# Second normalisation on GpSimd, earlier x1 rows and h2 turns, another expert order and no closing drain, in a one-core attention and mixture-of-experts block

## The chip, the cores and the metric

One core of one Trainium2 chip runs the whole program. The metric is the device time in microseconds (us). PE is the matrix engine (TensorE), DVE is VectorE, ACT is ScalarE, POOL is GpSimd and SP is SyncE, which here only issues DMAs.

## The reference

The input `x` is 2048 tokens of 512 features (4 x 512 x 512). Two blocks follow each other, each with a layer normalisation in front and a residual sum behind:

```
x = x + xattn_ffn(layernorm(x), token_ids)     # 4 experts, the expert is chosen by token id
x = x + moe_ffn(layernorm(x))                  # shared MLP (J = 1408) + 8 routed experts (I = 352),
                                               # top 2 of 8, capacity 640 rows for each expert
expert(h) = (silu(h @ Wg) * (h @ Wu)) @ Wd
```

In the first block Wg, Wu and Wd are the same 512 x 512 context matrix of the expert, so one matrix serves three times. All of it is fp32. The kernel gets that precision from PE by splitting each operand in a high and a low part and adding three products (low x high, high x low, high x high).

## The kernel before, in words

Every engine has its own instruction stream, written out by hand, and semaphores tie them together. DVE, ACT, POOL and PE take their instructions strictly in the order of the program, so the order in each stream is the schedule. There are three stages.

**Stage 1, the token-id experts (to about 150 us).** Tokens are sorted by expert into GT = 19 tiles of 128 rows. `pe_step(i)` does two groups of 12 matmuls of 512 columns for each tile (`by_ctx`, L1242: `z_of` and `y_of`) and two transposes (`turn`, L1232). POOL gathers the rows of x eight tiles ahead (`gather`, L439), computes two inverse roots for each tile (`root1`, `root2`, L454 and L456) and stores the result of each tile in DRAM (`scatter`, L447). DVE has the most work: for each tile it adds the residual (`x1_of`, L859), copies one column of token numbers (L860), takes the statistics of two tiles (`stats`, L819 and L821), makes the first normalisation (`norm_x`, L831) and the second one (`norm_x1`, L853), multiplies (`times_u`, L844) and splits off low parts (`copy_lo`, L739). Each row that `scatter` stores holds x1, the token number and h2 (the normalised x1). POOL's loop is `gather(i+8)`, `root2(i)`, `root1(i+4)`, `scatter(i)`. DVE's `dve_rest(i)` makes `norm_x1(i)` last.

**Stage 2, the shared MLP (about 150 to 530 us).** h2 comes back from DRAM in four blocks of four tiles (`load_h2`, L355), each of four DMAs with pieces of 512 bytes. DVE transposes each of the 16 tiles (`turn_h2(u)`, L865), ACT copies the high part (`hi_h2(u)`), DVE makes the low part (`lo_h2(u)`). `TURNS` = 10: `turn_h2(u)` stands in stage 1's step u + 10. The residual x1 comes back as well (`load_x1(b)`, L360) into the tile `acc`, to which DVE adds every product (`add_down`, L946). The work is cut in NJ = 11 column chunks times four row blocks; n = j * 4 + b counts them. For each n PE does `gate_block`, `up_block` (12 matmuls each, L1306) and the `down_block` (12, L1337) of n - 1. `dve_block` for n multiplies (L981), does `add_down` for n - 1, makes the low part of the activation and, for the first n, has turns and low parts of h2 hung in by `h2_early`, `h2_middle` and `h2_late`; `turns_of(n)` hangs ACT's `hi_h2` in. From n = 1 to 4 DVE waits for `load_x1(n - 1)` ahead of its `add_down`. The order on SP is

```
load_h2(0); load_h2(1); hold(s_tt, BT); load_h2(2); hold(s_x1, GT); load_h2(3)
load_x1(0); hold(s_tt, 2 * BT); load_x1(1); hold(s_tt, 3 * BT); load_x1(2); load_x1(3)
```

**Stage 3, eight routed experts (about 530 us to the end).** Each expert has CT = 5 row tiles of 128, in two halves (tiles 0 and 1, tiles 2 to 4), and six units: unit u is half u // 3 and column chunk u % 3 (`up_unit`, L1419). `down_unit(e, t)` (L1432, nine matmuls) gives a row tile. DVE weights it and adds it to the rows read back from the output (`weighted`, L1150), and POOL stores it in the output (`store_out`, L518). The rows of the next expert may be read (`gather_out`, L510) only once those of the last one are all stored, since two experts can hold the same token. `gather_out` first copies two index columns (L506, L507), which the loop over the experts needs, and then issues five gathers and waits for all five. `load_g(e + 2)` (L499) loads the input rows two experts ahead. PE's order in an expert is unit 0, down 2 of the expert before, unit 1, down 3, unit 2, down 4, unit 3, down 0, unit 4, down 1, unit 5.

**The end.** After expert 7, PE does for tiles 2, 3 and 4 first the parts of two chunks and then the third chunk of each (27 matmuls in all), DVE weights the three tiles, and POOL stores them and waits until they have landed. The program's block then closes (recorded at L98): the engines meet, and POOL runs a DRAIN instruction before it lets the others go.

Of the kernel before, what the change touches and what calls it, by code (L numbers as in the profile page):

```python
# [53 lines left out]
def turns_of(n):  # L54

    return (((), (9, 10)), ((11,), ()), ((12, 13), (14, 15)))[n] if isinstance(n, int) and n < 3 else ((), ())


def routed_block_program(nc, x, ids, ctx_w, router, w_ug, w_dn, sh_ug, sh_dn, out):
# [38 lines left out]
    with ExitStack() as ctx:  # L98
# [76 lines left out]

        def is_first(j, b):

            return isinstance(j, int) and (j, b) == (0, 0)
# [63 lines left out]
        o_idx = sb("o_idx", [P, CT], I32)  # L242
        p_idx = sb("p_idx", [P, CT], I32)
# [17 lines left out]
        s_idx = sem("index_column_staged")  # L261
# [38 lines left out]
        block = ctx.enter_context(nc.Block())  # L300
# [3 lines left out]
        def _(sp):  # L304
# [53 lines left out]
            def load_x1(b):  # L358

                sp.dma_start(acc[:, b * BT:(b + 1) * BT, :],  # L360
                             xh_rows[b * N:(b + 1) * N, 0:D].rearrange("(r p) d -> p r d", p=P)).then_inc(s_yin[b], 16)
# [34 lines left out]
            with sp.Fori(1, E) as e:  # L396
                for c in range(NC):
                    load_expert(e, c)


        @block.gpsimd
        def _(pool):
# [39 lines left out]

            def scatter(k):
# [32 lines left out]
            for i in range(GT):  # L476
# [3 lines left out]
                if i + 4 < GT:  # L480
                    root1(i + 4)
                scatter(i)
# [10 lines left out]
            def load_g(e, tiles):  # L493

                for t in tiles:
                    if isinstance(e, int) and e == 0:
                        pool.wait_ge(s_gst[t], 64 * E)
                    hold(s_t3, (e - 1) * CT + t + 1)
                    pool.dma_start(g_in[:, t, 0:D], g_rows.rearrange("(e t) p d -> e t p d", e=E)[e, t]  # L499
                                   ).then_inc(s_gin[t], 16)  # L500

            def gather_out(e):

                hold(s_put, 16 * CT * e)
                staged = e * 2 + 2
                pool.tensor_copy(o_idx[:, :], get2[:, bass.ds(e * CT, CT)]).then_inc(s_idx, 1)  # L506
                pool.tensor_copy(p_idx[:, :], put2[:, bass.ds(e * CT, CT)]).then_inc(s_idx, 1)  # L507
                hold(s_idx, staged)
                for t in range(CT):
                    pool.indirect_dma_start(out_new[:, t], None, of,  # L510
                                            bass.IndirectOffsetOnAxis(ap=o_idx[:, t:t + 1], axis=0),
                                            bounds_check=T - 1, oob_is_err=False).then_inc(s_oin[t], 16)
                for t in range(CT):
                    hold(s_oin[t], 16 * (e + 1))

            def store_out(e, t):
                hold(s_y3, e * CT + t + 1)
                pool.indirect_dma_start(of, bass.IndirectOffsetOnAxis(ap=p_idx[:, t:t + 1], axis=0),  # L518
                                        out_new[:, t], None, bounds_check=T - 1, oob_is_err=False).then_inc(s_put, 16)

            def store_block(b):

                for t in range(b * BT, (b + 1) * BT):
                    pool.wait_ge(s_add, NBLK * BT - NT + t + 1)
                    pool.indirect_dma_start(of, bass.IndirectOffsetOnAxis(ap=tok_i[:, t:t + 1], axis=0),
                                            acc[:, t], None, bounds_check=T - 1, oob_is_err=False).then_inc(s_out, 16)

            def pool_expert(e, first, ahead, last):
                if not first:
# [7 lines left out]
                if ahead:  # L537
# [21 lines left out]
            pool_expert(0, True, True, False)  # L559
            with pool.Fori(1, E - 2) as e:  # L560
                pool_expert(e, False, True, False)
            pool_expert(E - 2, False, False, False)
            pool_expert(E - 1, False, False, True)
            for t in range(HALF[1][0], CT):
                store_out(E - 1, t)
            pool.wait_ge(s_put, 16 * SLOTS)
# [3 lines left out]
        def _(act):  # L570
# [24 lines left out]
            def act_step(i):  # L595
# [16 lines left out]
            hi_h2(GT - 3 - TURNS)  # L612
            act_step(GT - 1)
            hi_h2(GT - 2 - TURNS)
# [47 lines left out]
            hi_h2(GT - 1 - TURNS)  # L662
# [66 lines left out]
        def _(dve):  # L729
# [121 lines left out]
            def norm_x1(k):  # L851
# [633 lines left out]
```

## Time and profile before

| | us |
|---|---|
| three runs, median (lowest to highest) | 803.04 (801.46 to 805.02) |
| the profiled execution's own time | 802.97 |
| its span, first to last instruction | 801.1 |
| PE busy | 767.2 (96%) |
| DVE busy | 512.5 (64%) |
| ACT busy | 227.6 (28%) |
| POOL busy | 256.0 (32%) |
| mean granted clock of PE | 0.988 of full speed |

The profile gives busy times, the chain of work that ended last, who waited for whom, and the instructions in order of time. A timeline row reads: start, duration, engine, line, operation, output <- inputs, shapes, count, and in brackets the idle time before it and what ended that. In a row of the stretches each engine's busy time is followed by its number of instructions. POOL's busy time leaves out waits and the DRAIN.

### The profile page before, as it was taken

To read this page: it belongs to the slowest core of one execution; us is meant where nothing else is said; L and a number is where in the kernel's file an instruction comes from. 1 tells how busy PE (TensorE), PEld (TensorE's weight loads), DVE (VectorE), ACT (ScalarE), POOL (GpSimd) and SP (SyncE) were. 2 spreads that over 40 slices of the span, in tenths; PEclk is the share of its full clock that TensorE was granted. 3 is DMA by queue.
4 is the path that set the end of the run, shared out by engine and by line. 5 is a ranking of instruction groups with operands and counts; after the bars stand their busy time and mean duration, and the time that the engine had idled before them with its cause. 6 is when DMAs were issued, how large, how long until landed. Compare 5 with 4: busy or idle time off the path is not lost.

```text
span 801.1 us, 12991 instructions
## 1 busy us (share of the span) xinstructions
PE 767.2 (96%) x3884; PEld 654.3 (82%) x3885; DVE 512.5 (64%) x940; ACT 227.6 (28%) x422; POOL 256.0 (32%) x341
## 2 busy tenths in 40 slices
PE   6899999979999999999999999999989999999992
PEld 6688888757788888888888888899979999999992
DVE  7788899774365876745455454877566665765621
ACT  4222333322122321212212212434333343443310
POOL 2555543200062000243443000275243454344241
PEclk9999999989999999999999999999999999999997
DMA  8332653390101101198997110368375664754321
GB/s 285 113 123 93 172 145 116 93 284 1 39 4 45 40 0 41 45 247 236 251 254 204 39 39 0 125 229 266 112 221 158 191 199 140 240 153 159 119 82 47
DMA packets 99119, 107.17 MB, mean 134 GB/s; under 512 B 20398, under 2 KB 76718, under 8 KB 99088
## 3 DMA queue, kind: packets, MB, share of 16 engines
q0 software_dynamic: 18896, 57.72, 22.6%
q1 hardware_dynamic: 80192, 49.07, 21.8%
q8 instruction: 15, 0.25, 0.1%
q14 instruction: 16, 0.13, 0.0%
HBM read 75.16 MB, written 35.28 MB: 138 GB/s over the span
## 4 chain that ended last, share of the span: by engine, by line
PE 89%; DMA 3%; DVE 3%; issue 2%; POOL 1%; ACT 0%; SPq 0%; DVEq 0%; POOLq 0%; ACTq 0%
PE ps L1306 28%; PE ps L1419 19%; PE ps L1337 14%; PE ps L1242 13%; PE ps L1432 10%; PE ps L1232 2%; PE ps L1215 1%; DMA acc<-xh_rows 1%; PE ps L1348 1%; DMA acc<-out_x,o_idx 1%; DMA acc<-in_ctx 1%; DVE acc L946 1%; DMA out_x<-acc,p_idx 1%; PE ps L1364 0%; POOL acc L439 0%
## 5 line engine op out<-in xcount | busy, mean ns | idle before, releaser
L1306 PE MATMUL ps<-area_b,area_a 128*128 128x512 f32 x1032 | 243.9, 392 | 5.1 <-ACT area_b L573 4.1
L1306 PEld LDWEIGHTS ps<-area_b,area_a 128*128 128x128 f32 x1032 | 194.5, 189 | 47.2 <-ACT area_b L573 4.5
L1419 PE MATMUL ps<-area_a 128*128 (+5 forms) x1152 | 175.7, 309 | 3.0 <-DVE gated L1140 2.3
L1419 PEld LDWEIGHTS ps<-area_a 128*128 128x128 f32 (+1 forms) x1152 | 169.2, 180 | 10.0 <-issue 3.8
L1337 PE MATMUL ps<-area_a 128*128 128x512 f32 x528 | 127.1, 389 | 2.1 <-DVE area_a L739 2.1
L1337 PEld LDWEIGHTS ps<-area_a 128*128 128x128 f32 x528 | 99.0, 188 | 23.4 <-issue 2.5
L946 DVE TENSOR_TENSOR acc<-acc,ps 128x512 f32<-128x512 f32 x176 | 115.0, 683 | 4.4 <-DMA acc<-xh_rows 4.4
L1242 PE MATMUL ps<-area_a,area_b 128*128 x456 | 114.7, 400 | 1.0 <-ACT area_b L573 1.0
L981 DVE TENSOR_TENSOR gated<-gated,ps 128x512 f32<-128x512 f32 x44 | 30.2, 687 | 119.0 <-PE ps L1306 119.0
L1242 PEld LDWEIGHTS ps<-area_a,area_b 128*128 128x128 f32 x456 | 82.8, 188 | 18.5 <-issue 1.9
L1432 PE MATMUL ps<-area_b 128*128 (+2 forms) x360 | 89.9, 395 | 0.0
L489 POOL DMA_INDIRECT rows<-xh_rows,pos x40 | 41.8, 1046 | 136.9 <-DVE ve L1092 85.8
L1432 PEld LDWEIGHTS ps<-area_b 128*128 128x128 f32 (+1 forms) x360 | 66.3, 189 | 12.3
L518 POOL DMA_INDIRECT out_x<-acc,p_idx x40 | 41.4, 1034 | 88.6 <-DVE acc L1150 76.6
L644 ACT ACTIVATE gated<-ps 128x512 f32<-128x512 f32 x44 | 26.3, 598 | 145.9 <-PE ps L1306 145.9
L739 DVE TENSOR_TENSOR area_a<-raw_u,area_a 128x512 fp32r<-128x512 f32 (+1 forms) x68 | 43.1, 661 | 24.0 <-ACT area_a L573 23.2
L573 ACT ACTIVATE area_a<-gated 128x512 fp32r<-128x512 f32 x44 | 27.8, 633 | 99.9 <-DVE gated L981 98.9
L573 ACT ACTIVATE area_b<-gated 128x256 fp32r<-128x256 f32 (+3 forms) x48 | 22.6, 471 | 102.4 <-DVE gated L1140 100.8
L1140 DVE TENSOR_TENSOR gated<-gated,ps 128x256 f32<-128x256 f32 (+3 forms) x48 | 23.0, 480 | 43.5 <-PE ps L1419 43.3
L573 ACT ACTIVATE area_b<-ps 128x512 fp32r<-128x512 f32 x54 | 31.4, 596 | 56.7 <-PE ps L1232 49.2
L510 POOL DMA_INDIRECT acc<-out_x,o_idx x40 | 41.1, 1026 | 17.1 <-issue 9.9
L1150 DVE SCALAR_TENSOR_TENSOR acc<-ps,slot_w,acc 128x512 f32<-128x512 f32 x40 | 29.9, 750 | 25.3 <-DMA acc<-out_x,o_idx 13.0
(162 smaller groups left out, 680.2 us busy)
## 6 DMA issues: line engine op xcount, KB each, us to landing
g_rows<-rows SPq DMA_DIRECT2D x160, 64.0 KB
rows<-g_rows POOLq DMA_DIRECT2D x40, 256.0 KB, 4.7
raw_u<-in_L_ffn_w_up_gate SPq DMA_DIRECT2D x32, 256.0 KB
raw_u<-n_L_ffn_shared_w_up_gate SPq DMA_DIRECT2D x22, 256.0 KB
acc<-in_ctx SPq DMA_DIRECT2D x4, 1024.0 KB, 8.9
acc<-xh_rows SPq DMA_DIRECT2D x4, 1024.0 KB, 12.1
raw_d<-in_L_ffn_w_down SPq DMA_DIRECT2D x16, 256.0 KB
acc<-xh_rows SPq DMA_DIRECT2D x12, 256.0 KB, 4.8
```

Of the source, the lines that this page charges most:

```text
L489: pool.indirect_dma_start(g_in[:, t], None, half_rows, bass.IndirectOffsetOnAxis(ap=pos2[:, w:w + 1], axis=0), bounds_check=2 * T - 1, oob ...
L510: pool.indirect_dma_start(out_new[:, t], None, of, bass.IndirectOffsetOnAxis(ap=o_idx[:, t:t + 1], axis=0), bounds_check=T - 1, oob_is_err ...
L518: pool.indirect_dma_start(of, bass.IndirectOffsetOnAxis(ap=p_idx[:, t:t + 1], axis=0), out_new[:, t], None, bounds_check=T - 1, oob_is_err ...
L573: act.activation(dst, src, ACT.Copy).then_inc(signal, 1)
L739: dve.tensor_tensor(dst, src, hi.bitcast(F32), ALU.subtract).then_inc(signal, 1)
L946: dve.tensor_tensor(y, y, ps[:, 2 + t, :], ALU.add).then_inc(s_add, 1)
L981: dve.tensor_tensor(gated[:, b % 2], gated[:, b % 2], ps[:, 1, :], ALU.mult).then_inc(s_mul, 1)
L1242: mm = pe.matmul(ps[:, bank, :], lhs[:, a, k, :], area_a[:, bass.ds(e * (2 * KD * D) + (b * KD + k) * D, D)], start=(n == 0), stop=(n == 3 ...
L1306: mm = pe.matmul(ps[:, g, :], weights[:, g, w, k, :], h2_t[:, b, m, k, :], start=(i == 0), stop=(i == 3 * KD - 1))
L1337: mm = pe.matmul(ps[:, 2 + t, :], a2_t[:, b % 2, a, t * P:(t + 1) * P], sh_d[:, w, :], start=(i == 0), stop=(i == 2))
L1419: mm = pe.matmul(ps[0:m, g, 0:n], up_w[:, c, g, w, k, 0:m], g_t[:, e % 2, a, k, t0 * P:t1 * P], start=(i == 0), stop=(i == 3 * KD - 1))
L1432: mm = pe.matmul(ps[:, 2 + t % 4, :], a3_t[0:CH[c], c, a, t * P:(t + 1) * P], dn_w[0:CH[c], e % 2, c, w, :], start=(a == LO and c == 0), s ...
```

## The change

- DVE no longer makes the second normalisation and the token column; POOL does both in `norm_x1(k)`, between `root1(i + 4)` and `scatter(i)`.
- `load_x1(0)` goes ahead of the wait for the last x1 tile and of `load_h2(3)`. The rows of blocks 0 and 1 change places in `acc` (`home`).
- `turn_h2` 6 to 11 and their high and low parts go several places earlier on DVE and ACT.
- In an expert, PE does down 2 and down 3 of the expert before right after unit 0 and down 4 after unit 1, DVE's `weighted` follows, and `down_unit` waits for less.
- POOL's loop over the experts is written out, so the index copies are gone; `load_g` of tiles 0 to 2 goes ahead of the wait for the gathered rows.
- At the end, PE finishes tile 2 ahead of tile 4's first part.
- The block closes without POOL's DRAIN; SP waits for the last stores in POOL's place.

```diff
-    return (((), (9, 10)), ((11,), ()), ((12, 13), (14, 15)))[n] if isinstance(n, int) and n < 3 else ((), ())
+    return (((), ()), ((), ()), ((12, 13), (14, 15)))[n] if isinstance(n, int) and n < 3 else ((), ())
...
+        def home(b):
+            return slice((4, 0, 8, 12)[b], (4, 0, 8, 12)[b] + BT)
...
-        block = ctx.enter_context(nc.Block())
+        block = ctx.enter_context(nc.Block(no_gpsimd_drain=True))
...
             load_h2(2)
+            hold(s_tt, 2 * BT)
+            load_x1(0)
             hold(s_x1, GT)
             load_h2(3)
-            load_x1(0)
-            hold(s_tt, 2 * BT)
             load_x1(1)
...
+            sp.wait_ge(s_put, 16 * SLOTS)
...
+            def norm_x1(k):
+                pool.tensor_copy(xh[:, k % 4, D:D + 1], put1_f[:, k:k + 1]).then_inc(s_tok, 1)
+                pool.wait_ge(s_rs2, k + 1)
+                pool.tensor_scalar(h2(k % 4), x1(k % 4).rearrange("p (k q i) -> p k q i", q=4, k=KD), mv2[:, 0:1],
+                                   rstd2[:, 0:1], ALU.subtract, ALU.mult).then_inc(s_h2, 1)
...
+                norm_x1(i)
                 scatter(i)
...
             def gather_out(e):
-                hold(s_put, 16 * CT * e)
-                staged = e * 2 + 2
-                pool.tensor_copy(o_idx[:, :], get2[:, bass.ds(e * CT, CT)]).then_inc(s_idx, 1)
-                pool.tensor_copy(p_idx[:, :], put2[:, bass.ds(e * CT, CT)]).then_inc(s_idx, 1)
-                hold(s_idx, staged)
+                after(pool, s_put, 16 * CT * e)
...
-                for t in range(CT):
-                    hold(s_oin[t], 16 * (e + 1))
...
                 gather_out(e)
-                if ahead:
+                if e + 2 < E:
                     load_g(e + 2, (0, 1, 2))
+                for t in range(CT):
+                    pool.wait_ge(s_oin[t], 16 * (e + 1))
...
-                if inside(i, TURNS + 2, GT - 1):
+                if TURNS + 2 <= i < GT - 2:
                     hi_h2(i - TURNS - 2)
+                if i == GT - 2:
+                    hi_h2(5)
+                    hi_h2(6)
...
-            hi_h2(GT - 3 - TURNS)
+            hi_h2(7)
+            hi_h2(8)
             act_step(GT - 1)
-            hi_h2(GT - 2 - TURNS)
+            hi_h2(9)
+            hi_h2(10)
...
-            def norm_x1(k):
-                dve.wait_ge(s_rs2, k + 1)
-                dve.tensor_scalar(h2(k % 4), x1(k % 4), mv2[:, 0:1], rstd2[:, 0:1],
-                                  ALU.subtract, ALU.mult).then_inc(s_h2, 1)
...
-                dve.tensor_copy(xh[:, k % 4, D:D + 1], put1_f[:, k:k + 1]).then_inc(s_tok, 1)
...
                     stats_x1(i)
+                if i == GT - 3:
+                    lo_h2(5)
+                    turn_h2(7)
...
+                if i == GT - 3:
+                    lo_h2(6)
+                    turn_h2(8)
...
+                if i == GT - 4:
+                    turn_h2(6)
...
                 if isinstance(n, int) and n == 0:
-                    lo_h2(9)
-                    turn_h2(10)
+                    lo_h2(10)
+                    lo_h2(11)
...
             stats_x1(GT - 2)
-            lo_h2(6)
-            turn_h2(7)
-            norm_x1(GT - 2)
+            lo_h2(7)
+            turn_h2(9)
             lo_a1(GT - 1)
-            lo_h2(7)
-            turn_h2(8)
+            lo_h2(8)
+            turn_h2(10)
+            lo_h2(9)
+            turn_h2(11)
             x1_of(GT - 1)
             lo_up_shared(0, 0)
             stats_x1(GT - 1)
             lo_up_shared(0, 1)
-            norm_x1(GT - 1)
-            lo_h2(8)
-            turn_h2(9)
...
             def down_unit(e, t):
-                after(pe, s_y3, e * CT + t - (t > 0))
+                after(pe, s_y3, e * CT + (t == 4))
...
-                    if u < 3 and not first:
-                        down_unit(e - 1, 2 + u)
+                    if u == 0 and not first:
+                        down_unit(e - 1, 2)
+                        down_unit(e - 1, 3)
+                    if u == 1 and not first:
+                        down_unit(e - 1, 4)
...
+            early_down(2)
+            early_down(3)
+            late_down(2)
+            early_down(4)
+            late_down(3)
+            late_down(4)
```

## Rows read from the trace of the kernel before

**Rows 1.** Busy time of each engine in stretches, PE's granted clock, DMA share, GB/s
```profile
120.00:140.00 20.00, 20.00 (x101) 16.46 (x100) 18.53 (x40) 7.10 (x14) 6.92 (x14) 1.00 0.37 114
138.70:174.80 36.10, 31.39 (x137) 24.57 (x135) 26.83 (x50) 11.35 (x20) 6.36 (x10) 1.00 0.67 196
174.80:181.60 6.80, 4.27 (x9) 2.99 (x10) 4.55 (x8) 1.60 (x3) 0.00 (x0) 0.50 0.52 121
...
580.00:600.00 20.00, 16.99 (x102) 14.87 (x101) 12.96 (x23) 7.07 (x16) 9.97 (x13) 1.00 0.73 226
```
**Rows 2.** Block close, line 98: durations in ns, first and last start
```profile
L98 POOLq DRAIN  x1: 9056/9056/9056, 791.8 to 791.8; - x1
```
**Rows 3.** Timeline of the end
```profile
785.41 2.12 DVE L1150 SCALAR_TENSOR_TENSOR acc<-ps,slot_w,acc 128x512 f32<-128x512 f32 x3 [3.04 <-PE ps L1432]
...
786.96 0.97 POOL L518 DMA_INDIRECT out_x<-acc,p_idx  x1 [5.25 <-DVE acc L1150]
...
789.52 0.97 POOL L518 DMA_INDIRECT out_x<-acc,p_idx  x1 [0.30 <-issue]
```
**Rows 4.** Timeline from expert 0 to expert 1
```profile
570.64 0.75 DVE L1150 SCALAR_TENSOR_TENSOR acc<-ps,slot_w,acc 128x512 f32<-128x512 f32 x1 [0.80 <-PE ps L1432]
...
576.74 0.71 POOL L506 COPY o_idx<-get 128x5 int32 x1 [3.37 <-DMA out_x<-acc,p_idx]
...
579.09 1.07 POOL L510 DMA_INDIRECT acc<-out_x,o_idx  x1 [1.03 <-issue]
...
584.83 0.75 DVE L1150 SCALAR_TENSOR_TENSOR acc<-ps,slot_w,acc 128x512 f32<-128x512 f32 x1 [6.22 <-DMA acc<-out_x,o_idx]
...
586.80 2.29 PE L1419 MATMUL ps<-area_a 128*96 x12 [1.63 <-DVE gated L1140]
```
**Rows 5.** Timeline from stage 1 to stage 2
```profile
150.56 0.69 DVE L859 TENSOR_TENSOR rows<-acc,ps 128x512 f32<-128x512 f32 x1 [1.04 <-PE ps L1242]
...
152.66 0.66 DVE L739 TENSOR_TENSOR area_a<-raw_u,area_a 128x512 fp32r<-128x512 f32 x1
152.84 0.53 POOL L454 TENSOR_SCALAR ve<-mv 128x1 f32<-128x1 f32 x1 [3.27 <-DVE mv L821]
...
154.06 0.55 DVE L853 TENSOR_SCALAR rows<-rows,mv,rstd 128x512 f32<-128x512 f32 x1 [0.74 <-POOL rstd L456]
...
155.46 1.03 POOL L447 DMA_INDIRECT xh_rows<-rows,put  x1 [1.44 <-DVE rows L853]
...
167.27 1.28 DVE L946 TENSOR_TENSOR acc<-acc,ps 128x512 f32<-128x512 f32 x2 [4.42 <-DMA acc<-xh_rows]
...
176.86 2.08 PE L1306 MATMUL ps<-area_b,area_a 128*128 128x512 f32 x4 [4.07 <-ACT area_b L573]
...
179.41 5.86 PE L1306 MATMUL ps<-area_b,area_a 128*128 128x512 f32 x20 [0.47 <-DVE area_b L739]
```
**Rows 6.** The chain that ended last, in order of time: start, us, what
```profile
159.66 7.59 DMA acc<-xh_rows
...
237.60 5.44 PE ps L1306 x24
...
565.61 2.79 PE ps L1419 x24
```
**Rows 7.** Timeline over one tile of stage 1, POOL's and one of DVE
```profile
62.69 1.04 POOL L439 DMA_INDIRECT acc<-in_x,get  x1 [0.37 <-issue]
64.05 0.19 POOL L454 TENSOR_SCALAR ve<-mv 128x1 f32<-128x1 f32 x1 [0.32 <-DVE mv L821]
...
65.26 0.55 POOL L456 TENSOR_TENSOR rstd<-ve,expo 128x1 f32<-128x1 f32 x1
...
68.30 0.67 DVE L831 TENSOR_SCALAR rows<-acc,mv,rstd 128x512 f32<-128x512 f32 x1
...
69.12 1.04 POOL L439 DMA_INDIRECT acc<-in_x,get  x1 [0.38 <-issue]
```
**Rows 8.** Another POOL operation, by line and shape: count, busy us, mean ns, idle
```profile
L418 POOL TENSOR_SCALAR_AFFINE_SELECT ident<-ident 128x128 f32<-128x128 f32 x1 | 0.3, 294 | 0.2 <-POOL restart L416 0.2
```

More of the change, by code:

```diff
@@ L174, in g_turned, with acc_tile @@
             return g_t[:, e % 2, part, :, t * P:(t + 1) * P].rearrange("p k (j i) -> p k j i", j=4)
+        def home(b):
+            return slice((4, 0, 8, 12)[b], (4, 0, 8, 12)[b] + BT)
+        def acc_tile(u):
+            return acc[:, home(u // BT)][:, u % BT]
         def is_first(j, b):
@@ L525, in store_block, with pool_expert @@
                     pool.indirect_dma_start(of, bass.IndirectOffsetOnAxis(ap=tok_i[:, t:t + 1], axis=0),
-                                            acc[:, t], None, bounds_check=T - 1, oob_is_err=False).then_inc(s_out, 16)
-            def pool_expert(e, first, ahead, last):
-                if not first:
+                                            acc_tile(t), None, bounds_check=T - 1, oob_is_err=False).then_inc(s_out, 16)
+            def pool_expert(e):
+                if e > 0:
                     for t in range(HALF[1][0], CT):
@@ L532, in pool_expert @@
                 gather_out(e)
-                if ahead:
+                if e + 2 < E:
                     load_g(e + 2, (0, 1, 2))
+                for t in range(CT):
+                    pool.wait_ge(s_oin[t], 16 * (e + 1))
                 for t in range(*HALF[0]):
                     store_out(e, t)
-                if ahead:
+                if e + 2 < E:
                     load_g(e + 2, (3, 4))
@@ L558, in _ @@
             pool.wait_ge(s_out, 16 * NT)
[L559 to L563, printed above, removed]
+            for e in range(E):
+                pool_expert(e)
             for t in range(HALF[1][0], CT):
                 store_out(E - 1, t)
-            pool.wait_ge(s_put, 16 * SLOTS)
         @block.scalar
@@ L661, in _ @@
             hi_up_shared(0, 1)
-            hi_h2(GT - 1 - TURNS)
+            hi_h2(11)
             for j in range(ROUTING):
@@ L944, in add_down @@
                 after(dve, s_dn, (j * NB + b) * BT + t + 1)
-                y = acc[:, b * BT + t, :]
+                y = acc_tile(b * BT + t)
                 dve.tensor_tensor(y, y, ps[:, 2 + t, :], ALU.add).then_inc(s_add, 1)
             def h2_early(n):
-                if isinstance(n, int) and n == 1:
-                    lo_h2(11)
                 if isinstance(n, int) and n == 2:
@@ L958, in h2_middle @@
                 if isinstance(n, int) and n == 0:
-                    lo_h2(9)
-                    turn_h2(10)
+                    lo_h2(10)
+                    lo_h2(11)
             def h2_late(n):
-                if isinstance(n, int) and n == 0:
-                    lo_h2(10)
-                    turn_h2(11)
                 if isinstance(n, int) and n == 1:
@@ L1170, in dve_expert @@
                     dve_unit(e, u)
+                    if u < 3 and first:
+                        lo_expert_down(0, u)
+                    if u == 0 and not first:
+                        weighted(e - 1, 2)
+                        weighted(e - 1, 3)
+                    if u == 1 and not first:
+                        weighted(e - 1, 4)
                     if u < 3:
-                        if first:
-                            lo_expert_down(0, u)
-                        else:
-                            weighted(e - 1, 2 + u)
                         if not last:
@@ L1448, in pe_expert @@
                     up_unit(e, u)
-                    if u < 3 and not first:
-                        down_unit(e - 1, 2 + u)
+                    if u == 0 and not first:
+                        down_unit(e - 1, 2)
+                        down_unit(e - 1, 3)
+                    if u == 1 and not first:
+                        down_unit(e - 1, 4)
                     if 3 <= u < 5:
@@ L1457, in _, with early_down, late_down @@
             pe_expert(E - 1, False, True)
-            for t in range(HALF[1][0], CT):
+            def early_down(t):
                 after(pe, s_y3, (E - 1) * CT + t - 3)
                 down_part(E - 1, t, range(NC - 1))
-            for t in range(HALF[1][0], CT):
+            def late_down(t):
                 down_part(E - 1, t, range(NC - 1, NC)).then_inc(s_d3, 1)
+            early_down(2)
[4 more added lines that the diff above has]
+            late_down(4)
 _INS = ['x', 'itok_BxS_13_99985', 'ctx_2048', 'L0_ffn_router', 'L0_ffn_w_up_gate', 'L0_ffn_w_down',
```

26 lines of the change are left out of this document (11 added, 15 removed).

## The prediction

> **What bounds the kernel now.** I read the busy times by stretch first, then the end, then the two places where PE stands still, then POOL's loop. PE is the bound nearly everywhere: from 120 to 140 us it is busy for all 20 us, with DVE at 18.5 us close behind [rows 1]. So what an edit is worth is the PE idle time that it removes, plus what lies behind PE's last matmul. The rows show three such places. At the end POOL's DRAIN takes 9.06 us in which nothing else runs [rows 2], behind three stores that POOL issues one after another [rows 3]. From 580 to 600 us PE is busy for 16.99 of 20 us, idle 3.0 [rows 1]: expert 1 waits for output rows that could be read only after expert 0's were stored [rows 4]. From 138.7 to 181.6 us PE is idle 36.10 - 31.39 = 4.7 and 6.80 - 4.27 = 2.5 us, and in the second stretch its granted clock is 0.50, the lower of its two levels (1.2 for 2.4 GHz), so 4.27 us of work cost 2.1 us more: 9.4 us in all [rows 1]. The timeline there [rows 5] and the chain [rows 6] show DVE held for 4.42 us by the rows of x1, the last four h2 turns behind that, and PE waiting 4.07 us for the high part of the last one.
>
> **The sum** is made against the profiled execution's 802.97 us (span 801.1, 1.9 around it), which agrees with the median, 803.04.
>
> **No drain: -9.1.** The DRAIN starts at 791.8, when the last store has landed, and takes 9.06 us [rows 2]. SP's wait for the same landing replaces POOL's, and nothing is queued behind it. No row shows whether work is left that the closing of the program must then wait for: between 0 and 9.06 us are gained. I take 9.1, since the span ends just behind the DRAIN and in the 2 us before it POOL issues nothing.
>
> **Order of the last matmuls: -0.6.** Tile 2 is complete after 15 of 27 matmuls, not after 21. At 5.44 / 24 = 0.227 us each [rows 6] its weighting ends 1.4 us sooner, at 784.8 for 786.16 [rows 3]. Tiles 3 and 4 are ready when they were, by 786.85 and 787.53. A store starts 0.8 us behind its rows (786.16 to 786.96) and 1.28 us behind the store before it ((789.52 - 786.96) / 2). So they start at 785.6, 787.65 and 788.93, for 789.52.
>
> **Order in an expert and no index copies: -3.0.** Down 4 moves ahead of unit 2, so its rows are weighted 24 matmuls, 2.8 us, sooner [rows 6]. From that weighting, 570.64, to the first gather, 579.09, all is serial. 2.35 us of it (576.74 to 579.09) is the copies and what follows them [rows 4]; a DMA behind a wait needs 0.8 us anyhow [rows 3], so 1.5 go. The first gathered rows are used at 584.83, and would be there 4.3 us sooner, at about 580.5. PE's first wait is 1.63 us before 586.8 and all of them are 3.0 us; with DVE free 4.3 us sooner they go. The other experts show no PE wait and gain only slack. Stores and gathers stay as many. `load_g` ahead of the gathers' wait costs nothing: it stands behind turns of an earlier unit. If the gathers land 2 us later than here, 1 us of it comes back.
>
> **x1 rows and h2 turns: -6.2.** Without the rows of x1 as a bar, what is late next is h2's last block, which cannot be loaded before the last tile is stored. The chain, step by step: x1 of the last tile at 150.56 as before. DVE has five turns and low parts of 0.60 to 0.65 us ahead of it, from 147.2 to 150.3, where it waited for PE for 1.04 us [rows 5]; this just fits. The inverse root is ready at 154.02. POOL's normalisation (below) is 0.4 us slower than DVE's with its copy ahead. Its store may meet low parts of DVE that read two SBUF tiles, which now come 2 us sooner: 0.65 us more. So h2's last block is 1.1 us late. It had landed by about 164.4: x1's block landed at 159.66 + 7.59 = 167.25 [rows 6], and its 1 MB needs 2.8 us at the 370 GB/s of that queue. That makes 165.5. From there DVE does two turns (1.3), low, turn, low, turn (2.5), the product (0.65), five operations of the block before (3.2) and two low parts (1.3): the last low part is ready at 174.5, the last high part at 171.9. PE gets there after 84 matmuls from 150.4, at 169.5. It waits 2.4 us, does four matmuls, waits 1.7 us, and has 20 left: 174.5 + 4.5 = 179.0. Before, these end at 179.41 + 5.86 = 185.27 [rows 5]. The gain is 6.2 us, of the 9.4 above. Bounds: 2.8 if the clock falls as before, 9.4 if nothing is left to wait for. The 12 DMAs of x1 and h2 are as many as before; only x1's first, 1 MB, moves to about 142 us. It goes past SP's wait for the last tile and h2's last four DMAs, in a stretch whose mean DMA share is 0.67 and mostly filled later [rows 1].
>
> **Normalisation and token copy on POOL: 0.** DVE loses 0.55 + 0.13 us for each of 19 tiles. While PE is busy for all of a stretch this gives nothing. At steps 15 and 16 it makes the room for the turns above. POOL gains both. One element per partition costs 0.19 us there [rows 7], and 128 elements of another operation cost 0.294 [rows 8]; on that slope 512 elements cost 0.19 + 4 x 0.10 = 0.6 us. Four times the whole row gives 1.18, and a lock as below adds 0.34: bounds 0.5 and 1.5. I take 0.75, near the slope, for the longer access pattern. A tile's cycle on POOL is: scatter to gather 1.3 (as for the stores above), the gather 1.04 and a gap, the two roots 1.76 (64.05 to 65.81), copy and gap 0.3, normalisation, 0.9 to the scatter (154.61 to 155.46 [rows 5]). That is 5.4 us plus the normalisation = 6.15, under PE's period of 6.43 (69.12 - 62.69) [rows 7]. At 1.5 us it is 6.9: over the eleven tiles with a gather POOL falls back by 11 x 0.45 = 5.0 us. Of this 2.5 are slack, from `root1`'s end at 65.8 to its use in the first normalisation at 68.3 [rows 7]; so 2.5 us would show.
>
> What DVE and POOL do to each other is in one row: POOL's one-element operation, 0.19 us elsewhere [rows 7], takes 0.53 at 152.84, and ends when DVE's subtraction of two SBUF tiles does, 152.66 + 0.66 [rows 5]. The Trainium skill (SBUF — State Buffer, "SBUF: two separate sides") says that the pair of ports is an exclusive lock, on which the loser fully blocks; the row agrees, 0.34 us lost. In the steady loop DVE does no such operation at that point, so it changes nothing there.
>
> The Trainium skill (GPSIMD Reference, "Elementwise — side-by-side cycle accounting") gives 1.8 cycles an element for its tight case, 0.77 us for 512, and 2.6 for two inputs. By that, an estimate, the normalisation would take 0.96 to 1.3 us, the cycle 6.35 to 6.7, and the sum would be worse by 0 to 0.5 us.
>
> Sum: 802.97 - 9.1 - 0.6 - 3.0 - 6.2 = 784.1 us.
>
> **The rivals.**
>
> *The clock falls once more.* PE keeps waits of 2.4 and 1.7 us; before, the lower clock came after PE had stood from 172.8 (176.86 less 4.07) to 174.8, 2.0 us [rows 1, 5], while 1.63 us at 585 did not bring it [rows 4]. For it: equal length. Against it: the work between. A stretch of 6.8 us, all busy, at half clock costs 3.4: 787.5 us. 15%.
>
> *The drain's work shows elsewhere.* What it cleans up is waited for behind the last instruction. For it: 9.06 us is a long time for nothing, behind all of POOL's indirect DMAs. Against it: the last store had landed before. 784.1 + 9.1 = 793.2 us. 7%.
>
> *POOL falls behind somewhat* (normalisation of 1.5 to 2 us): loss 11 x (N - 1.05) - 2.5, from 2.5 at 1.5 us to 8.0 at 2.0: 787 to 792 us. 8%.
>
> *POOL becomes the bound of stage 1, and the kernel slower.* Place: POOL's loop. Besides the above, without gathers the cycle is about 4.05 + N, so from 2.4 us on all other 8 tiles lose as well. At N = 3 us: 11 x 1.95 - 2.5 + 8 x 0.6 = 23.8, giving 807.9 us; it turns slower than before at N = 2.75. For it: the power on POOL needs 0.55 us for one element, so its per-element cost can be high. Against it: [rows 8]. The Trainium skill (GPSIMD Reference, "Engine selection") wants elementwise work on VectorE. 4%.
>
> *The loads do not move as hoped* (the early x1 or turn 11 delays the last x1 tile, or h2 lands late): 2 to 3 us less gained, 786.5 us. 8%.
>
> **How the numbers follow.** The forecast has 58%. 784.1 has bounds of its own of 781 (nothing left to wait for) to 787. With the clock, the late loads and most of POOL's cases the range 780.0 to 789.5 holds 8 in 10 and a little more; the drain's case and the slower one are left out. A measurement of this kernel can tell 0.5%, 4 us, from no change. Faster by more than that is every case but POOL as the bound, and a mixture of the drain's case with losses: 0.93, 0.02 and 0.05.
>
> **What would show it.** Right: no DRAIN at line 98; the last three stores start 2.0 and 1.3 us apart; PE idle under 0.5 us around expert 1's start, and the gather under 1 us behind the landing; PE idle of 3 to 5 us between 150 and 181 us at full clock, with the second wait on the last low part; POOL's normalisation at 0.6 to 1.0 us and PE without waits from 35 to 138 us. Wrong: PE idle times in stage 1 with POOL as releaser; a span that ends long behind the last store; a PE clock of 0.50 in stage 2.

## The result and the profile after

| | before | after |
|---|---|---|
| median (lowest to highest), us | 802.58 (800.07 to 805.41, 20 runs) | 799.68 (797.76 to 802.55, 20 runs) |
| the profiled execution's own time, us | 802.97 | 801.81 |
| its span, us | 801.1 | 800.0 |
| last x1 tile on DVE, at | 150.56 | 164.35 |
| start of the last store, at | 789.52 | 797.48 |

The ratio is 0.9964, with a 95% interval of 0.9949 to 0.9978: 2.9 us faster, where 18.9 were predicted. The time lies outside the predicted range of 780.0 to 789.5.

First the price on which the fourth term stood, in the groups of POOL by shape (count, busy us, mean ns, idle before):

```profile
L451 POOL TENSOR_SCALAR rows<-rows,mv,rstd 128x512 f32<-128x512 f32 x19 | 41.6, 2190 | 0.0
```

The normalisation takes 2.19 us in the mean, not 0.75. One tile's cycle on POOL shows what that does (timeline of POOL):

```profile
63.15 2.32 POOL L451 TENSOR_SCALAR rows<-rows,mv,rstd 128x512 f32<-128x512 f32 x1
66.35 1.13 POOL L458 DMA_INDIRECT xh_rows<-rows,put  x1 [0.89 <-POOL rows L451]
67.79 1.04 POOL L444 DMA_INDIRECT acc<-in_x,get  x1 [0.31 <-issue]
68.90 0.18 POOL L465 TENSOR_SCALAR ve<-mv 128x1 f32<-128x1 f32 x1
69.17 0.57 POOL L467 TENSOR_TENSOR rstd<-ve,expo 128x1 f32<-128x1 f32 x1
69.82 0.19 POOL L465 TENSOR_SCALAR ve<-mv 128x1 f32<-128x1 f32 x1
70.10 0.55 POOL L467 TENSOR_TENSOR rstd<-ve,expo 128x1 f32<-128x1 f32 x1
70.61 0.18 POOL L449 COPY rows<-put_f 128x1 f32<-128x1 f32 x1
70.78 2.31 POOL L451 TENSOR_SCALAR rows<-rows,mv,rstd 128x512 f32<-128x512 f32 x1
```

POOL waits for nobody here: each gap stands behind its own work. From 63.15 to 70.78 are 7.63 us for a tile, 5.31 beside the 2.32 of the normalisation, where PE alone would need 6.43 [rows 7]. POOL has become the bound. The stretches show PE giving way (columns as in [rows 1]):

```profile
60.00:80.00 20.00, 18.55 (x91) 14.36 (x90) 11.87 (x24) 5.06 (x9) 16.48 (x23) 1.00 0.27 93
120.00:140.00 20.00, 19.14 (x96) 15.53 (x95) 18.96 (x38) 6.75 (x12) 16.20 (x25) 1.00 0.50 143
...
187.90:194.70 6.80, 5.73 (x13) 4.04 (x14) 3.09 (x6) 0.55 (x2) 0.00 (x0) 0.50 0.78 189
580.00:600.00 20.00, 20.00 (x119) 18.84 (x118) 12.89 (x22) 7.41 (x15) 9.22 (x11) 1.00 0.63 177
```

PE's waits (engine, line waited for: us in total, times, longest) name DVE and ACT, though, not POOL:

```profile
PE ps L1238 <- DVE gated L854: 7.5, 9, 1.0
PE ps L1312 <- ACT area_b L578: 5.1, 1, 5.1
```

POOL stands one link behind. DVE waits for POOL's inverse root in `norm_x`. It also waits in `stats` for POOL's normalisation of the tile before (`after(dve, s_h2, k)`), since the tile `mv2` of the statistics exists once and that normalisation still reads it. PE waits for DVE, as this stretch of the timeline shows:

```profile
101.25 0.55 DVE L841 TENSOR_SCALAR rows<-acc,mv,rstd 128x512 f32<-128x512 f32 x1 [1.05 <-POOL rstd L467]
...
103.78 0.69 DVE L829 BATCH_NORM_STATS2 part<-rows 128x6 f32<-128x512 f32 x1 [1.38 <-POOL rows L451]
...
106.13 0.66 PE L1238 MATMUL ps<-ident,gated 128*128 128x128 f32 x4 [0.86 <-DVE gated L854]
```

The delay then runs through to stage 2 (timeline):

```profile
156.31 0.73 DVE L869 STREAM_TRANSPOSE ps<-acc 128x512 f32<-128x512 f32 x1 [3.77 <-DMA acc<-xh_rows]
...
164.35 0.69 DVE L864 TENSOR_TENSOR rows<-acc,ps 128x512 f32<-128x512 f32 x1 [0.61 <-PE ps L1248]
...
170.87 1.10 POOL L458 DMA_INDIRECT xh_rows<-rows,put  x1 [0.85 <-POOL rows L451]
...
174.98 1.90 SPq L359 DMA_DIRECT2D rows<-xh_rows  x4
...
181.91 1.32 DVE L869 STREAM_TRANSPOSE ps<-rows 128x512 f32<-128x512 f32 x2 [5.52 <-DMA rows<-xh_rows]
...
188.50 2.08 PE L1312 MATMUL ps<-area_b,area_a 128*128 128x512 f32 x4 [5.11 <-ACT area_b L578]
...
191.04 6.56 PE L1312 MATMUL ps<-area_b,area_a 128*128 128x512 f32 x20 [0.47 <-DVE area_b L749]
```

The late stores also hold up h2's third block (the turn at 156.31, 3.77 us), so the early turns work against the last tile: with the old turns and the same normalisation on POOL its x1 came at 160.13 (below, the norm on POOL alone). The last low part's matmuls end at 197.60 instead of 185.27 [rows 5]: 12.3 us later where the prediction had 6.2 sooner.

The end is as predicted (timeline):

```profile
794.15 0.97 POOL L525 DMA_INDIRECT out_x<-acc,put  x1 [6.61 <-DVE acc L1153]
...
796.21 0.97 POOL L525 DMA_INDIRECT out_x<-acc,put  x1 [1.09 <-DVE acc L1153]
797.48 0.97 POOL L525 DMA_INDIRECT out_x<-acc,put  x1 [0.30 <-issue]
```

The stores start 2.06 and 1.27 us apart, and the span ends 2.5 us behind the start of the last one, where it was 11.6 (801.1 less 789.52 [rows 3]). No DRAIN of POOL is left at line 98.

### The profile page after: what moved, and what is told of

Its sections match the earlier page's. It is cut to its first block, busy times and chain, and to the rows that moved or that the text cites. A ratio compares the mean times of both kernels' runs of the same rounds, so it can differ in the third digit from the quotient of the medians.

```text
span 800.0 us, 12764 instructions
## 1 busy us (share of the span) xinstructions
PE 770.9 (96%) x3884; PEld 654.6 (82%) x3885; DVE 502.4 (63%) x902; ACT 228.7 (29%) x422; POOL 300.1 (38%) x363
## 4 chain that ended last, share of the span: by engine, by line
PE 78%; POOL 12%; issue 4%; DMA 3%; DVE 3%; SPq 0%; ACT 0%; POOLq 0%; DVEq 0%; ACTq 0%
PE ps L1312 28%; PE ps L1425 21%; PE ps L1343 14%; PE ps L1438 10%; POOL rows L451 4%; POOL rstd L467 2%; POOL xh_rows L458 2%; POOL acc L444 2%; PE ps L1221 1%; DMA xh_rows<-rows,put 1%; PE ps L1354 1%; DMA acc<-xh_rows 1%; POOL ve L465 1%; DMA acc<-in_ctx 1%; DMA rows<-xh_rows 1%
## 5 line engine op out<-in xcount | busy, mean ns | idle before, releaser
L1425 PE MATMUL ps<-area_a 128*128 (+5 forms) x1152 | 173.8, 308 | 0.0
L525 POOL DMA_INDIRECT out_x<-acc,put x40 | 42.0, 1051 | 119.8 <-DVE acc L1153 80.3
L518 POOL DMA_INDIRECT acc<-out_x,get x40 | 42.4, 1060 | 27.2 <-DMA out_x<-acc,put 14.7
L532 POOL DMA_INDIRECT out_x<-acc,tok_i x16 | 17.0, 1060 | 82.5 <-DVE acc L956 79.4
```

The lines of the kernel that those rows point to most:

```text
L518: pool.indirect_dma_start(out_new[:, t], None, of, bass.IndirectOffsetOnAxis(ap=get2[:, w:w + 1], axis=0), bounds_check=T - 1, oob_is_err= ...
L525: pool.indirect_dma_start(of, bass.IndirectOffsetOnAxis(ap=put2[:, w:w + 1], axis=0), out_new[:, t], None, bounds_check=T - 1, oob_is_err= ...
L1425: mm = pe.matmul(ps[0:m, g, 0:n], up_w[:, c, g, w, k, 0:m], g_t[:, e % 2, a, k, t0 * P:t1 * P], start=(i == 0), stop=(i == 3 * KD - 1))
```

## The experiments

Two theories stood at first. **Price:** POOL's normalisation costs three times what was assumed, all of the loss is in POOL's cycle, and the other terms hold. **Transition:** the other terms, the early turns above all, are smaller too. All ratios are to the kernel before on the same chip, with 95% intervals.

### One part undone: the norm back on DVE

```diff
-                norm_x1(i)
                 scatter(i)
...
+                dve.tensor_copy(xh[:, k % 4, D:D + 1], put1_f[:, k:k + 1]).then_inc(s_tok, 1)
...
+                if inside(i, 0, GT):
+                    norm_x1(i)
```

> The kernel after with the second normalisation and the token copy back on DVE, all else as changed. Theory (POOL's normalisation of 2.1 to 2.3 us makes POOL the bound of stage 1, and every other step of the change does what the prediction said): PE without waits from 40 to 138 us, the last x1 tile at about 151 us, 20 us of matmuls ending at 179 +- 1.5 us for 185.3 before, 783.5 to 786 us, ratio to before 0.976 to 0.980. Rival (the early x1 rows and h2 turns cost something themselves, by a delayed last tile or a late h2 block): that point is at 183 to 190 us, 788 to 795 us, ratio 0.982 to 0.99.

788.93 us, ratio 0.984 [0.9817, 0.9863]. So the move to POOL costs (0.9964 - 0.984) x 802 = 9.9 us, and about 6 us of the predicted 18.9 are missing even without it: the rival came true, not the theory. The chain's place at the start of stage 2 (timeline):

```profile
168.19 1.32 DVE L868 STREAM_TRANSPOSE ps<-rows 128x512 f32<-128x512 f32 x2 [3.99 <-DMA rows<-xh_rows]
...
174.77 1.20 PE L1315 MATMUL ps<-area_b,area_a 128*128 128x512 f32 x4 [3.58 <-ACT area_b L571]
177.32 7.47 PE L1315 MATMUL ps<-area_b,area_a 128*128 128x512 f32 x20 [1.35 <-DVE area_b L742]
```

h2's last block is turned at 168.19 and not at 165.5, PE waits 3.6 and 1.4 us (2.4 and 1.7 were predicted), and 20 matmuls take 7.47 us where 4.5 were assumed: the clock fell again. One thing is not as in the prediction, though. DVE keeps the 0.55 + 0.13 us a tile that the prediction had counted on for the early turns.

### One part alone: the norm on POOL

```diff
+                norm_x1(i)
                 scatter(i)
...
-                if inside(i, 0, GT):
-                    norm_x1(i)
```

> The kernel before with only the second normalisation and the token copy moved to POOL. Theory (POOL's cycle of 7.6 us replaces PE's 6.43 from about tile 2 on while there are gathers): stage 1 ends 9 to 14 us later, the time is 812 to 818 us, ratio 1.011 to 1.019. Rival (POOL's cost counts only together with the earlier turns and the early x1 rows): under 808 us.

815.85 us, ratio 1.0166 [1.0137, 1.0194]: 13.3 us slower, as the theory of the price has it. It is more than the 9.9 us above, but both carry 2 to 3 us of uncertainty. PE's largest wait in stage 1 is nearly the same as after (7.5 us in 9 waits):

```profile
PE ps L1229 <- DVE gated L851: 7.4, 9, 0.9
```

### One part alone: no drain

```diff
-        block = ctx.enter_context(nc.Block())
+        block = ctx.enter_context(nc.Block(no_gpsimd_drain=True))
...
+            sp.wait_ge(s_put, 16 * SLOTS)
...
-            pool.wait_ge(s_put, 16 * SLOTS)
```

> The kernel before with only the DRAIN left out and SP waiting for the last stores. Theory: 9.1 us less, 793.5 to 794.5 us, ratio 0.988 to 0.9895. Rival (part of its work is waited for behind the last instruction, so that the time outside the span grows from 1.9 us): ratio above 0.992.

792.78 us, ratio 0.9889 [0.987, 0.9908]: 8.9 us. The whole drain is saved, and the time outside the span is 1.8 us (796.53 less 794.7) where it was 1.9: it shows nowhere else.

### The price by itself

In the kernel before, 21 operations were put on POOL at 252 us, where it waits for the routing tables: seven forms, three times each, each waiting for the one before. Their output is not used.

```diff
+            probes = (lambda: pool.tensor_scalar(q4, k4, m, r, ALU.subtract, ALU.mult),
+                      lambda: pool.tensor_scalar(dst, src, m, r, ALU.subtract, ALU.mult),
+                      lambda: pool.tensor_scalar(dst, src, 1.0, 2.0, ALU.subtract, ALU.mult),
...
+                      lambda: pool.tensor_scalar(dst, src, m, None, ALU.subtract),
+                      lambda: pool.tensor_copy(dst, src))
```

> The kernel before with 21 added POOL operations (seven kinds, three times) in the time in which POOL waits for the routing tables. Theory A (POOL pays for each element, about 3.7 ns with two operations and pointer scalars): the flat 512-element form takes 2.0 us as well, 256 elements 1.1, 128 elements 0.65. Theory B (the broken access pattern of 32-element runs costs it): the patterned form takes 2.07 us, the flat one 0.6 to 1.0 us. Theory C (the second operation or the pointers cost it): one operation alone, or constants for pointers, takes about half. The kernel's time does not change by more than 0.5%.

Each form by its line (durations in ns: lowest, median, highest):

```profile
L555 POOL TENSOR_SCALAR rows<-rows,mv,rstd x3: 2080/2081/2082, 252.0 to 274.4; 128x512 f32<-128x512 f32 x3
```
```profile
L556 POOL TENSOR_SCALAR rows<-rows,mv,rstd x3: 2075/2080/2182, 254.2 to 276.6; 128x512 f32<-128x512 f32 x3
```
```profile
L557 POOL TENSOR_SCALAR rows<-rows x3: 1924/1926/1927, 256.3 to 278.9; 128x512 f32<-128x512 f32 x3
```
```profile
L558 POOL TENSOR_SCALAR rows<-rows,mv,rstd x3: 1220/1221/1327, 258.3 to 280.9; 128x256 f32<-128x256 f32 x3
```
```profile
L559 POOL TENSOR_SCALAR rows<-rows,mv,rstd x3: 792/808/1309, 259.8 to 282.2; 128x128 f32<-128x128 f32 x3
```
```profile
L560 POOL TENSOR_SCALAR rows<-rows,mv x3: 1562/1564/1567, 260.7 to 283.1; 128x512 f32<-128x512 f32 x3
```
```profile
L561 POOL COPY rows<-rows x3: 608/610/612, 262.3 to 284.8; 128x512 f32<-128x512 f32 x3
```

The one execution took 804.0 us. The access pattern costs nothing (2081 to 2080), so theory B is out. Theory A holds in kind: the price is per element, 3.3 ns for each of a row ((2080 - 808) / 384). Theory C had half the time for one operation or for constants, and they take 1.56 and 1.93 us. The kind of operation does matter: the second arithmetic step costs 0.5 us, and a copy, with none, takes 0.61, which is just what the prediction had for 512 elements. For 128 elements the operation of [rows 8] took 0.294 us and this one takes 0.81.

### The norm on POOL where POOL has time

As the first experiment, but POOL makes tiles 11 to 17, for which it has no gather any more.

```diff
+                if 11 <= i < GT - 1:
+                    norm_x1(i)
                 scatter(i)
...
-                if inside(i, 0, GT):
+                if inside(i, 0, 11):
                     norm_x1(i)
```

> e1 with the normalisation on POOL for tiles 11 to 17 only, where POOL has no gathers, and on DVE for tiles 0 to 10 and 18; all token copies on DVE. Theory (POOL's cycle decides: 5.3 us plus the normalisation with a gather, 1.3 us less without, so 6.1 us and under PE's 6.43 for these tiles): PE without waits to 138 us, 786 to 789 us, within 1.5 us of e1. Rival (the operation's length on POOL or the locks it takes hurt wherever it stands): PE waits from 105 us on, 791 us or more.

787.16 us, ratio 0.9809 [0.978, 0.9838]. Seven normalisations of 2.08 us on POOL cost PE nothing: in the trace PE is busy for all 103 us from 35 to 138 us. Not the length by itself does the harm, but the cycle that it makes too long.

### The norm on ScalarE

```diff
+            def norm_x1(k):
+                act.wait_ge(s_rs2, k + 1)
+                act.activation(h2(k % 4), ..., ACT.Identity, bias=shift2[:, 0:1], scale=rstd2[:, 0:1])
...
+                pool.tensor_scalar(shift2[:, :], rstd2[:, :], mv2[:, 0:1], -1.0, ALU.mult, ALU.mult)
```

> The kernel after with the second normalisation on ACT (Identity with the inverse root as scale and a shift that POOL makes in one more one-element operation), the token copy on DVE. Theory (what the change wanted was DVE's time at the stage's end, and an engine that is idle 70% gives it without a longer chain): ACT needs 0.6 us for it, PE has no waits up to 138 us, the wait of 0.8 us for the last tile's low part is gone, 785.5 to 788 us, ratio 0.980 to 0.983. Rival (ACT's order delays its copies for PE, or it loads a function table): above 790 us.

786.73 us, ratio 0.9801 [0.9774, 0.9827]. ACT takes 0.82 us for one, not the 0.6 of the expectation, but the theory held. Here DVE has the room that the prediction gave it, and the start of stage 2 can be laid beside the predicted chain (timeline):

```profile
150.44 0.67 DVE L871 TENSOR_TENSOR rows<-acc,ps 128x512 f32<-128x512 f32 x1
...
165.95 1.32 DVE L877 STREAM_TRANSPOSE ps<-rows 128x512 f32<-128x512 f32 x2 [3.81 <-DMA rows<-xh_rows]
...
172.54 1.39 PE L1320 MATMUL ps<-area_b,area_a 128*128 128x512 f32 x4 [3.40 <-ACT area_b L575]
175.08 7.23 PE L1320 MATMUL ps<-area_b,area_a 128*128 128x512 f32 x20 [1.16 <-DVE area_b L756]
```

The prediction had 150.56, 165.5, 171.9 and 174.5 for these four starts. Only the last 20 matmuls miss clearly, 7.23 us for 4.5: the clock again.

### h2's last block alone on its queue

The first experiment, with x1's blocks 1 to 3 held back until h2's last one has landed.

```diff
             load_h2(3)
+            hold(s_hin[3], 64)
             load_x1(1)
```

> e1 (norm on DVE, the rest as changed), with SP waiting until h2's last block has landed before it issues the x1 rows of blocks 1 to 3. In e1 that block needed 8.5 us from its first issue to the turn that waited for it, where the prediction had 6.7. Theory (the 3 MB of x1 issued right behind share the DMA engines with it): 5.5 to 7 us from issue to turn, PE's last wait 1.5 to 2.5 us shorter, 786 to 788 us, ratio 0.980 to 0.983. Rival (its own 512-byte pieces set the time): 8 us or more, and a time equal to e1's within 1 us, ratio 0.984 to 0.986.

787.6 us, ratio 0.9823 [0.9796, 0.9849]. In the trace the turn comes 7.6 us behind the first of the block's DMAs, not 8.5. Neither the theory's 5.5 to 7 us nor the rival's 8 or more came, and the ratios don't tell the two kernels apart. The traces barely do: with x1's blocks right behind, the same stretch took 8.5, 8.7, 8.9 and 8.9 us in four traces but 7.5 with the norm on ScalarE, and with the block alone 7.6 and 7.4.

### The new expert order alone

The kernel before with the order in the experts and of the last matmuls and without index copies; the drain stays. Then the same without the drain.

```diff
                     if u == 0 and not first:
+                        down_unit(e - 1, 2)
+                        down_unit(e - 1, 3)
...
-                pool.tensor_copy(o_idx[:, :], get2[:, bass.ds(e * CT, CT)]).then_inc(s_idx, 1)
```

> The kernel before with only the steps of stage 3: down 2, 3 and 4 earlier, no index copies, input loads ahead of the wait, the end in the new order; the DRAIN stays. Theory: PE has no wait at expert 1's start (3.0 us before) and the last store starts 0.6 us sooner, 3.6 us less, ratio 0.9955 (0.9945 to 0.9965). Rival (something else waits in its place): ratio above 0.998.

> The kernel before with no closing drain and the new order in the experts and of the last matmuls, without index copies, and nothing else of the change. Theory from the traces (stage 3 is 3.9 us shorter and the last store 0.6 us sooner in every trace with these edits): 0.9889 - 4.5 / 802 = 0.9833, range 0.982 to 0.9845. Rival: the term is what the ratio of the run with these edits and the drain gave, 1.7 us (0.9979): 0.986 to 0.9875.

799.64 us, ratio 0.9979 [0.9963, 0.9995], and 790.81 us, 0.9865 [0.9845, 0.9886]. The second less the drain's own 0.9889 is -0.0024. Twice the term is near 1.8 us, not 3.6 and not the 4.5 of the profiled executions. The first run's interval alone (0.5 to 3.0 us) leaves 3.6 out, 0.9979 lies between the theory's range and the rival's, and the second run's rival held.

### The early rows and turns alone

Without the drain, too, so that it stands beside the third experiment.

```diff
             load_h2(2)
+            hold(s_tt, 2 * BT)
+            load_x1(0)
             hold(s_x1, GT)
             load_h2(3)
...
+                if i == GT - 4:
+                    turn_h2(6)
```

> The kernel before with no closing drain (0.9889 by itself) and the early x1 rows and h2 turns, and nothing else of the change. The prediction's term would give 0.9889 - 6.2 / 802 = 0.981. Theory from the traces: the term is 0.5 to 3 us, as h2's last block takes 8.5 us from its first DMA to its turn, the last x1 tile is 1 to 2 us later, and the clock falls for 6.8 us all the same: ratio 0.985 to 0.9885, the first row of a product behind stage 1 at 187 us as with the normalisation on DVE. Rival: the term is what was predicted, and the experts' term is the one that is small: 0.9805 to 0.983.

790.56 us, ratio 0.9859 [0.9833, 0.9885]; less 0.9889 it is -0.0030, 2.4 us instead of 6.2, within the range of the theory. Its trace also bears on why the experts' term is small. This is expert 1 with the old order (timeline of POOL):

```profile
574.34 0.19 POOL L514 COPY o_idx<-get 128x5 int32 x1 [2.37 <-DMA out_x<-acc,p_idx]
574.47 0.18 POOL L515 COPY p_idx<-put 128x5 int32 x1
575.68 1.27 POOL L518 DMA_INDIRECT acc<-out_x,o_idx  x1 [1.03 <-issue]
```

and this the stretch in which PE stood for 3.0 us before [rows 1]:

```profile
580.00:600.00 20.00, 19.66 (x127) 17.85 (x126) 15.23 (x28) 8.40 (x19) 9.29 (x11) 1.00 0.81 262
```

The copies take 0.19 and 0.18 us, not 0.71 and 0.66 [rows 4], and the store before them landed 1 us sooner. So PE's wait at expert 1 is 0.3 us with no change to that code. It is the exception among the traces, though. Five have the old order, and in the other four PE waits 3.0 us (before), 2.4 (norm on POOL alone), 2.6 (no drain alone) and 2.8 (price by itself), with copies of 0.61 to 0.71 us. The same stretch with no drain alone:

```profile
580.00:600.00 20.00, 17.37 (x104) 15.46 (x103) 12.29 (x23) 7.40 (x17) 11.59 (x14) 1.00 0.62 199
```

The times of the kernel with the early turns alone fall in two groups, 788.17 to 789.41 us, with the traced one among them, and 791.71 to 792.42. No drain alone has its traced execution, with the wait, as the slowest of six, 796.53 to a median of 792.78. That would fit a wait of some 3 us that only some executions have. It is not shown, since each kernel has only one trace.

### PE kept busy where it stood

The kernel with the norm on ScalarE and 12 matmuls without use in PE's wait for h2's last block; once so, once with that block alone on its queue.

```diff
+                        if n == 3:
+                            pe.wait_ge(s_sl, n)
+                            for _ in range(12):
+                                pe.matmul(ps[:, 0, :], h2_t[:, 2, HI, 0, 0:P], h2_t[:, 2, HI, 0, :], ...)
                         pe.wait_ge(s_tth, (n + 1) * BT)
```

> The kernel with the normalisation on ScalarE, and 12 matmuls without use (2.9 us at the higher clock, into the bank that the next product starts afresh) put where PE waits 3.4 us for h2's last block. They leave nothing of the result out. Theory, the clock fell because PE stood there: PE's granted clock stays at 1.00 from 160 to 195 us, the low stretch of 6.8 us is gone (3.4 us of work gained), and the time is 783 to 784.5 us, ratio 0.9755 to 0.977, against 0.9801 without the fill. Rival one: the clock falls all the same, since the second wait of 1.2 us or the earlier work decides, and the ratio stays at 0.979 to 0.982. Rival two: the matmuls cost time of their own because h2's block is ready sooner than they end: up to 0.5 us more, ratio 0.981.

> As the run with the fill, and x1's second block is loaded only when h2's last block has landed. Theory: the turn after h2's last block comes 0.9 us sooner (7.5 instead of 8.5 us behind its first DMA), as the run without the fill showed; with the clock held that is worth 0.5 to 1 us: 782.5 to 784 us, ratio 0.975 to 0.977. Rival: the fill now is longer than the wait that is left (about 2.6 us for 2.9 us of matmuls), so that nothing more is gained: same ratio as with the fill alone within 0.001.

785.66 us, ratio 0.9791 [0.9767, 0.9814], and 786.19 us, 0.9806 [0.9785, 0.9827]. Neither can be told from 0.9801, and both theories' gains did not come. The clock did change. Mean granted clock and time of each execution:

```
norm on ScalarE:       0.995, 0.995, 0.995, 0.996   (median 786.73)
with the fill:         0.995 787.49   0.997 785.66   0.997 786.67   0.999 784.44   1.000 783.62
fill, block alone:     0.997 785.62 / 786.79 / 786.19 / 786.57      0.999 784.26
```

From 160 to 195 us the granted clock is 0.90 with the norm on ScalarE and 1.00 with the fill and the block alone:

```profile
160.00:195.00 35.00, 30.44 (x122) 22.57 (x121) 16.63 (x27) 7.54 (x13) 0.00 (x0) 0.90 0.50 142
```
```profile
160.00:195.00 35.00, 32.69 (x143) 24.61 (x142) 18.85 (x31) 8.30 (x15) 0.00 (x0) 1.00 0.50 142
```

The useless matmuls are in the 32.69. With the fill alone, the profiled execution still has 0.90 there. In it h2's last block came late (turned at 167.35, 165.84 with the block alone), and PE stood for 2.1 us behind the fill. Of ten executions with the fill nine have a mean clock of 0.997 or more. Of the sixteen with the early turns, the new order and no fill (norm on DVE, on ScalarE or on POOL for the late tiles) one has, and the others 0.995 or 0.996. So PE's standing still is part of what brings the clock down. In time only the three executions at 0.999 and 1.000 stand out, 783.62 to 784.44 us against the median of 786.73. Those at 0.997 (785.62 to 786.79) don't. The fill makes the gain likelier, but not certain.

## Why the prediction was wrong

| term | predicted | measured | from |
|---|---|---|---|
| no drain | -9.1 | -8.9 | no drain alone |
| last matmuls and expert order | -3.6 | -1.9 | 0.9865 less 0.9889 |
| x1 rows and h2 turns | -6.2 | -2.4 | 0.9859 less 0.9889, norm on DVE |
| normalisation on POOL | 0 | +9.9 | 0.9964 less 0.984 |
| sum | -18.9 | -3.3 | after: -2.9 |

The sum of the parts agrees with the whole. Each of the differences between two ratios is uncertain by about 2 to 3 us, since both intervals enter.

**The step that failed** is "Normalisation and token copy on POOL: 0", by its price. "On that slope 512 elements cost 0.19 + 4 x 0.10 = 0.6 us" took the slope from another operation [rows 8]. The bounds of 0.5 and 1.5 us came from the same row, so the true 2.08 to 2.32 lay outside. The cycle was right: 5.4 us plus the normalisation was forecast, 5.31 plus 2.32 came, and without gathers it is 6.0 to a forecast 4.05 + 2.08. So was the formula of the rival "POOL falls behind somewhat": at 2.32 us it gives 11 x 1.27 - 2.5 = 11.5 us, for 9.9 measured and 10.75 between the medians. That rival had 8%, for 1.5 to 2 us, and with the one beyond it, for 2.4 us and more, 12%; the measured price fell between the two. The evidence for a high price was named there (0.55 us for one element of the power) and then outweighed by the wrong neighbour. The Trainium skill (GPSIMD Engine Reference, "Elementwise — side-by-side cycle accounting") gives 1.8 cycles an element for its tight case, 0.77 us for 512. The traces don't agree for this operation: 2.08 us, and 0.61 for a copy. The rule of the Trainium skill (GPSIMD Engine Reference, "Engine selection"), elementwise work on VectorE, does agree: 0.55 us there [rows 5], 0.82 on ACT, 2.08 on POOL. Its remark that work with one input is roughly at line rate on GpSimd does not: this operation has one input tile and took 3.8 times as long as on VectorE.

**The second error** is the size of "x1 rows and h2 turns: -6.2". Most of it is the clock, which the rival "The clock falls once more" had at 15%. It fell in the profiled executions of before and after and of every experiment but the fill with the block alone. In after it was 0.50 from 187.9 to 194.7 us. The trace with the norm on ScalarE shows it best. There "this just fits" did fit (x1 of the last tile at 150.44), the turn came at 165.95 for 165.5, and 2.7 of the 3.3 us that are missing at the end of the 20 matmuls (182.31 for 179.0) are their slower run. That kernel's 786.73 us is near the rival's 787.5. "Its 1 MB needs 2.8 us" took for one block the rate of all the core's transfers together (373 GB/s from 168 to 174.8 us). The block needed 7.4 to 8.9 us from its first DMA to its turn, where the chain had about 6.7.

The -2.4 of the table is smaller for one more reason. It was measured with the normalisation on DVE, and there "this just fits" did not hold. In the first experiment's trace PE waited 0.8 us for a low part at 149.98, and x1 of the last tile came at 152.59 (0.5 us of which the whole stage is late from its start). So the term counts on DVE's room. The ratio with the norm on ScalarE, less that with the experts' order and no drain (0.9801 less 0.9865), gives 5.1 us for the early rows and turns and the room together, uncertain by nearly 3.

**The experts' term** was right in its mechanism (no PE wait at expert 1, the gather starts 3.5 us behind the last store instead of 6.7) and is 1.9 in place of 3.0 + 0.6 us. It was taken from one execution in which that wait was 3.0 us. Three other traces have 2.4 to 2.8, and one has 0.3. Why the medians give less than most traces is open, and so is how the wait spreads over all executions of the kernel before.

**Right** were the drain, its rival "shows elsewhere" being refuted, the order of the last matmuls (in the timeline the last store starts 2.16 us behind the end of the last matmul, 2.77 before), and that stage 1 would turn on POOL if the price were high. In PE's waits that did not show, since they name only DVE as releaser.

The best median of the kernels here is that with the norm on ScalarE and the fill, 785.66 us; its ratio isn't distinguishable from those without the fill or with POOL only for the late tiles, and only just from that with the norm on DVE (0.9791 to 0.984). All of them beat both kernels.

## What to carry to other kernels

An engine off the critical path with a cycle of 5.4 us under a period of 6.43 has 1.0 us of room and no more: work moved to it needs its price from the same operation with the same number of arithmetic steps, or bounds as far apart as ignorance is. If the price decides on which side the time falls, leave the move out or split it to the tiles where the cycle is shorter. And a wait of 2 or 3 us read from one execution is worth its mean over executions: look at it in more traces, and beside the spread of the times, before it enters a sum.

## What the hardware showed beyond that

- POOL's price of one elementwise operation on 128x512 fp32: 0.61 us as a copy, 1.56 with one arithmetic step, 1.93 with two and constants, 2.08 with two and pointers.
- In the steady loop the same operation took 2.31 to 2.32 us in nine tiles (2 to 10) and 2.08 in the others and at rest; what the 0.24 us are is not settled.
- Index copies of 128x5 on POOL took 0.61 to 0.71 us in four traces and 0.19 and 0.18 in a fifth, at the same place of the same code.
- Twelve matmuls whose output nobody reads made PE's clock hold in some executions: 783.62 us at a mean of 1.000 against 787.49 at 0.995 for the same kernel.
